# Rounding and rescaling of the feed-forward gated products moved to POOL, with the quantiser's buffers split in two that alternate

## The chip, the cores and the metric

The kernel runs on one core of a Trainium2 chip. The metric is the device time of one execution in microseconds (us); lower is better. The engines are PE (TensorE), DVE (VectorE), ACT (ScalarE), POOL (GpSimd) and SP, which only issues transfers.

## The reference, cut to what matters

A two-layer decoder with post-layer-norm over x of 32 sequences of 64 tokens, width 128, all float32: self-attention, cross-attention and a feed-forward network with FP4 quantisation (layer 0), then a linear-attention block, causal cross-attention and a mixture of eight experts (layer 1). The change touches the feed-forward network of layer 0 alone:

```python
def fp4_quant_dequant(x):            # blocks of 16 along the last dim
    scale = jnp.max(jnp.abs(xb), axis=-1, keepdims=True) / 6.0
    scale = jnp.maximum(scale, jnp.float32(1e-12))
    xn = xb / scale
    idx = jnp.searchsorted(_MID, jnp.abs(xn))
    q = _GRID[idx] * jnp.sign(xn) * scale
...
gate = fp4_linear(x, w_gate); up = fp4_linear(x, w_up)      # 128 -> 352
out = fp4_linear(silu(gate) * up, w_down)                   # 352 -> 128
x = _layernorm(x + out)
```

## The kernel before, in words

The 2048 tokens are four chunks of 512. Two chunks are in work at once, as streams s0 and s1 with buffers of their own; a loop of two passes covers all four. Within a stream the tokens lie in four tiles of 128. Each engine's program for one stream is a Python generator (`network`), and `weave` merges the generators of the two streams by a table of turn counts, `ORDER[engine]`. So each engine executes one fixed list, written ahead of time, in which s0 is some steps ahead of s1; an instruction whose wait isn't met holds everything behind it on that engine.

I write s0.2 for tile 2 of stream s0. In `ffn` a tile goes this way:

- PE multiplies the transposed tile with the gate and up weights (L630, two banks of PSUM). ACT takes the Silu of the gate (L931), DVE multiplies it with the up part into `hq` (L1252), the gated product, 128x352.
- DVE quantises `hq` in place, in nine steps of `quantize`: block maximum (L1051), scale (L1054), reciprocal (L1057), product with the reciprocal into `v` (L1060, `s_work`), exponent mask into `e` (L1064), `e` made into a rounding constant (L1067), then `v + e` (L1070), `v - e` (L1073), and `v` times the block's scale back into `hq` (L1076). `v`, `e`, the maximum and the reciprocal have one buffer for each stream, so a tile waits for the one before it (`hq_here`).
- PE transposes `hq` (L640), ACT copies it (L938), PE multiplies with the down weights (L620), DVE adds the residual and takes mean and variance (L1084, L1087, L1090), POOL makes 1/std in two small instructions (L1512 and the power L1515), DVE normalises into `x` (L1095).
- `hq` itself has two buffers. PE's list has for a tile: down product of tile u-2, gate and up of tile u, transposes of tile u-1.

The quantiser is also used for x ahead of the network (`quantize_x`, 128x256 pieces, L610 turns the result) and for the weights once. Then comes the linear block: L458 turns x, L944/L945 copy it, taps L1277/L1281, statistics L1288/L1293, POOL's L1521 and the power L1525 on 128x4, L1299 normalises, L652 turns it back, L663 and L664 multiply.

Of the kernel before, what the change touches and what calls it, by code (L numbers as in the profile page):

```python
# [23 lines left out]
I32 = mybir.dt.int32  # L24
U32 = mybir.dt.uint32
ALU = mybir.AluOpType
ACT = mybir.ActivationFunctionType
AX = mybir.AxisListType.X
# [3 lines left out]
P = 128  # L32
TILES = 4
# [9 lines left out]
FFN, FFN_PAD, BLOCK = 352, 384, 16  # L43
# [30 lines left out]
def steps(*names):  # L74
# [40 lines left out]
    "pool": (  # L115
        1, 1, 4, 1, 2, 2, 2, 1, 1, 5, 4, 2, 4, 6, 6, 2, 2, 2, 2, 6, 2, 2, 9, 9, 4, 2, 4, 6, 8, 8,),
}
# [32 lines left out]
def decoder(nc, x_in, ctx_in, mats_in, cols_in, fp4_gu_in, fp4_d_in, fc1_in, fc1b_in, fc2_in, bp_in, bo_in,  # L150
            router_in, wg_in, wu_in, eb_in, wo_in, bout_in, tables_in, cmask_in, identb_in, out):
    with ExitStack() as ctx:
# [18 lines left out]
        def signal(name):  # L171

            s = sem(name)
            cleared.append(s)
            return s
# [27 lines left out]
        def stream(k):  # L203
# [836 lines left out]
        def _(dve):  # L1040
# [195 lines left out]
            def ffn(h):  # L1236
                yield
                yield from quantize_x(h, 1)
                for u in range(TILES + 3):
# [6 lines left out]
                    if u < TILES:  # L1246
                        t = u
                        yield
                        dve.wait_ge(h.silu_here, t + 1)
                        if t >= 2:  # L1250
                            dve.wait_ge(h.hq_turned, t - 1)
                        dve.tensor_tensor(h.hq[:, t % 2, 0:FFN], h.sg[:, t % 2, :], h.ps[:, 1, 0:FFN], ALU.mult).then_inc(h.hidden, 1)  # L1252
                        yield
                        dve.wait_ge(h.hidden, t + 1)
                        if t:
                            dve.wait_ge(h.hq_here, t)
                        else:
                            dve.wait_ge(h.ffn_x, 2)
                        h3 = h.hq[:, t % 2, 0:FFN].rearrange("p (b k) -> p b k", k=BLOCK)
                        ins = yield from quantize(h, h3, h3, FFN // BLOCK, h.fq, 8 * (t + 2))  # L1260
                        ins.then_inc(h.hq_here, 1)

# [244 lines left out]
        def _(pool):  # L1507
# [19 lines left out]
            def residual(h, sub, bias):  # L1527
                yield
                for t in range(TILES):
# [3 lines left out]
                                   ALU.add).then_inc(h.resid_here, 1)  # L1533

            def norms(h, sub):
                for t in range(TILES):
                    yield from rstd(h, sub, t)

            def network(h):
                yield from norms(h, 0)  # L1540
                yield from residual(h, 1, bp)
                yield from norms(h, 1)
                yield from norms(h, 2)
                yield from block_rstd(h, 0)
# [98 lines left out]
```

## Time and profile before

| what | us |
|---|---|
| median of 3 runs (lowest, highest) | 846.2 (846.08, 848.11) |
| the profiled execution | 849.09 |
| its span on the core | 847.3 |
| DVE busy in the span | 559.9 |
| PE busy in the span | 663.4 |
| POOL busy in the span | 94.3 |

The profiled execution is longer than its span by 1.8 us of start and end, and stands 2.9 us above the median of the runs. Busy shares are averages over all stages; the feed-forward network is one short stage in each of the two passes.

### The profile page before, as it was taken

The numbers are of one execution on the slowest core, as the hardware profiler recorded it, in microseconds if no ns is written. First come the engines' busy times: TensorE is split into PE (matmuls) and PEld (weight loads), VectorE is DVE, ScalarE is ACT, GpSimd is POOL, SyncE is SP. The second block draws the span as 40 slices with busy tenths as digits, with TensorE's granted clock in tenths as the row PEclk, the third lists the DMA queues.
The fourth block names the chain that finished last, engine by engine and source line by source line (L and its number), as shares of the span: only waits on it lengthen the run. The fifth ranks groups of instructions, "written<-read, shape, count | busy, mean of one in ns | idle before, by whom it ended". The sixth has DMA issues, their size and how long they took to land.

```text
span 847.3 us, 13277 instructions
## 1 busy us (share of the span) xinstructions
PE 663.4 (78%) x5081; PEld 440.5 (52%) x5081; DVE 559.9 (66%) x1492; ACT 350.0 (41%) x568; POOL 94.3 (11%) x224
## 2 busy tenths in 40 slices
PE   1788479675889797999957965876668969889995
PEld 0557347443454374566635753564435436646663
DVE  6476667889676664554547685678967656465555
ACT  0653535221766552322227443622238546332220
POOL 0002100202102101000020020021120130100002
PEclk9999769677799898999989995796969989899998
DMA  9000100000000000000000000000000000000000
GB/s 320 17 2 14 37 1 2 0 1 0 2 1 1 1 2 1 1 1 0 1 28 2 2 1 1 2 1 1 0 2 1 1 0 2 2 0 1 1 1 25
DMA packets 8867, 10.11 MB, mean 12 GB/s; under 512 B 1240, under 2 KB 7776, under 8 KB 8288
## 3 DMA queue, kind: packets, MB, share of 16 engines
q1 hardware_dynamic: 8800, 9.22, 3.2%
q8 instruction: 42, 0.69, 0.3%
q14 instruction: 25, 0.20, 0.1%
HBM read 8.17 MB, written 1.05 MB: 11 GB/s over the span
## 4 chain that ended last, share of the span: by engine, by line
PE 60%; DVE 22%; ACT 11%; issue 4%; POOL 1%; another core or an unknown queue 0%; DMA 0%; SPq 0%; POOLq 0%; DVEq 0%
PE ps L780 14%; PE ps L542 8%; PE ps L771 6%; PE ps L479 6%; PE ps L498 5%; PE ps L465 2%; PE ps L725 2%; PE ps L730 2%; ACT s_k L857 2%; ACT s_probs L899 1%; DVE s_work L1060 1%; PE ps L553 1%; DVE s_r L1084 1%; PE ps L510 1%; ACT s_v L840 1%
## 5 line engine op out<-in xcount | busy, mean ns | idle before, releaser
L1011 ACT ACTIVATE s_k<-ps,eb 128x512 f32<-128x512 f32 x64 | 44.0, 687 | 136.0 <-PE ps L780 135.9
L1512 POOL TENSOR_TENSOR s_rs<-s_mv,eps 128x1 f32<-128x1 f32 x96 | 19.1, 201 | 640.1 <-DVE s_mv L1090 460.2
L1114 DVE TENSOR_REDUCE s_row_max<-ps 128x16 f32<-128x1024 f32 x48 | 58.6, 1221 | 46.8 <-PE ps L498 46.8
L1447 DVE SCALAR_TENSOR_TENSOR s_pT<-ps,eb,s_k 128x512 f32<-128x512 f32 x64 | 48.0, 749 | 57.0 <-ACT s_k L1011 53.7
L542 PE MATMUL ps<-s_v,s_pT 128*64 128x108 f32 x1536 | 82.0, 261 | 2.0 <-ACT s_headsT L890 1.7
L542 PEld LDWEIGHTS ps<-s_v,s_pT 128*64 128x64 f32 x1536 | 73.5, 138 | 11.9 <-issue 11.4
L879 ACT ACTIVATE s_pT<-ps 128x512 f32<-128x512 f32 x96 | 56.9, 595 | 51.0 <-PE ps L479 49.5
L479 PE MATMUL ps<-tabs,s_probs 128*128 128x128 f32 x384 | 64.8, 296 | 13.3 <-ACT s_probs L899 12.1
L771 PEld LDWEIGHTS ps<-wo,s_pT 128*128 128x128 f32 x512 | 61.7, 192 | 17.7 <-issue 12.4
L780 PE MATMUL ps<-s_xT,wg 128*128 128x512 f32 x128 | 69.5, 626 | 1.5 <-DVE s_pT L1447 1.1
L780 PE MATMUL ps<-s_xT,wu 128*128 128x512 f32 x128 | 68.9, 621 | 0.0
L498 PE MATMUL ps<-s_k,s_q 64*64 64x256 f32 x768 | 61.3, 444 | 8.9 <-ACT s_q L850 8.9
L771 PE MATMUL ps<-wo,s_pT 128*128 128x128 f32 x512 | 62.9, 276 | 3.1 <-DVE s_pT L1447 3.1
L479 PEld LDWEIGHTS ps<-tabs,s_probs 128*128 128x128 f32 x384 | 43.7, 148 | 35.6 <-ACT s_probs L899 17.1
L899 ACT ACTIVATE s_probs<-s_probs 128x1024 f32<-128x1024 f32 x48 | 50.4, 1054 | 26.1 <-DVE s_probs L1119 25.7
L1119 DVE TENSOR_TENSOR s_probs<-ps,s_row_max 128x1024 f32<-128x1024 f32 x48 | 58.7, 1223 | 1.5
L1515 POOL TENSOR_TENSOR s_rs<-s_rs,minus_half 128x1 f32<-128x1 f32 x96 | 52.9, 552 | 7.2
L1439 DVE SCALAR_TENSOR_TENSOR s_k<-ps,s_ew,s_k 128x128 f32<-128x128 f32 x128 | 36.0, 344 | 13.2 <-PE ps L771 13.2
L498 PEld LDWEIGHTS ps<-s_k,s_q 64*64 64x64 f32 x768 | 30.7, 154 | 25.2 <-ACT s_q L850 10.4
L780 PEld LDWEIGHTS ps<-s_xT,wu 128*128 128x128 f32 x128 | 25.4, 199 | 32.3 <-issue 32.3
L1129 DVE RECIPROCAL s_rden<-ps 128x16 f32<-128x16 f32 x48 | 12.2, 253 | 35.6 <-PE ps L542 35.5
L630 PE MATMUL ps<-gu_w,s_xT 128*128 128x352 f32 x64 | 29.9, 615 | 6.3 <-DVE s_hq L1252 5.8
(220 smaller groups left out, 1130.5 us busy)
## 6 DMA issues: line engine op xcount, KB each, us to landing
mats<-in_mats SPq DMA_DIRECT2D x1, 1216.0 KB, 8.7
s_cin<-in_ctx SPq DMA_DIRECT2D x4, 256.0 KB, 4.2
s_xin<-in_x SPq DMA_DIRECT2D x4, 256.0 KB, 4.6
wg<-in_wg SPq DMA_DIRECT2D x1, 1024.0 KB
wu<-in_wu SPq DMA_DIRECT2D x1, 1024.0 KB
wo<-in_wo SPq DMA_DIRECT2D x1, 1024.0 KB
out_x<-s_x SPq DMA_DIRECT2D x4, 256.0 KB, 2.4
fc<-in_fc SPq DMA_DIRECT2D x2, 256.0 KB
```

The lines of the kernel that those rows point to most:

```text
L479: ins = pe.transpose(h.ps[:, 2, tile(j)], h.probs[:, t % 2, 8 * part + 2 * j:8 * part + 2 * j + 2, :] .rearrange("p h k -> p (h k)"), ident)
L498: ins = pe.matmul(h.ps[S * b:S * b + S, half, 256 * side:256 * side + 256], h.q4[rows, side, S * sq:S * sq + S], h.k4[rows, sq, :, :].rear ...
L542: ins = pe.matmul(h.ps[S * b:S * b + S, 3, 18 * j:18 * j + WINDOW * (DK + 1)], h.pT[:, t % 2, j, S * b:S * b + S], h.v2_all[:, v0:v0 + WIN ...
L771: ins = pe.matmul(h.ps[:, 2, tile(t)], h.ehid[:, e % 2, m, tile(t)], wo[:, 2 * e + m, :], start=m == 0, stop=m == 1)
L780: ins = pe.matmul(h.ps[:, k, 0:TOK], w[:, n // 2, P * (n % 2):P * (n % 2) + P], h.xT[:, :], start=True, stop=True)
L879: act.activation(h.pT[:, t % 2, 4 * part:4 * part + 4, :].rearrange("p j q -> p (j q)"), h.ps[:, 2, :], ACT.Copy).then_inc(h.pT_here, 1)
L899: act.activation(h.probs[:, u % 2, :, :], h.probs[:, u % 2, :, :], ACT.Exp).then_inc(h.exped, 1)
L1011: act.activation(h.esg[:, n % 2, :], h.ps[:, 0, 0:TOK], ACT.Silu, bias=eb[:, 0, n:n + 1]).then_inc(h.e_silu, 1)
L1114: dve.tensor_reduce(h.row_max[:, t % 2, :], s3, AX, ALU.max).then_inc(h.max_here, 1)
L1119: dve.tensor_tensor(h.probs[:, t % 2, :, :], s3, h.row_max[:, t % 2, :].rearrange("p (h o) -> p h o", o=1).to_broadcast([P, H, S]), ALU.su ...
L1447: dve.scalar_tensor_tensor(h.ehid[:, (n // 2) % 2, n % 2, :], h.ps[:, 1, 0:TOK], eb[:, 1, n:n + 1], h.esg[:, n % 2, :], ALU.add, ALU.mult) ...
L1515: pool.tensor_tensor(h.rs[:, t % 2:t % 2 + 1], h.rs[:, t % 2:t % 2 + 1], minus_half[:, 0:1], ALU.pow).then_inc(h.rstd_here, 1)
```

## The change

The last three steps of the quantiser, for the gated products alone, become POOL instructions (`round_hidden`): add, subtract, and the product with the scale back into `hq`. DVE keeps the first six (`scale_hidden`). `v`, `e`, the maximum and the reciprocal now have two buffers for each stream, chosen by the tile's parity, placed in memory that the one buffer had (`hv`, `he`, `hmax`, `hrcp`). DVE's wait before a tile is for `hq_here` of the tile before the last, where it was for the last. POOL waits for DVE's sixth step by `scaled`; its own steps are chained by `rounded`. In POOL's generator the 1/std of a tile comes two tiles behind the rounding.

```diff
+            h.hv, h.he = placed(work, 0, 2, FFN), placed(work, QW, 2, FFN)
+            h.hmax, h.hrcp = (placed(t, 0, 2, FFN // BLOCK) for t in (h.qmax, h.qrcp))
...
                         dve.wait_ge(h.hidden, t + 1)
-                        if t:
-                            dve.wait_ge(h.hq_here, t)
-                        else:
+                        if t == 0:
                             dve.wait_ge(h.ffn_x, 2)
-                        h3 = h.hq[:, t % 2, 0:FFN].rearrange("p (b k) -> p b k", k=BLOCK)
-                        ins = yield from quantize(h, h3, h3, FFN // BLOCK, h.fq, 8 * (t + 2))
-                        ins.then_inc(h.hq_here, 1)
+                        if t >= 2:
+                            dve.wait_ge(h.hq_here, t - 1)
+                        yield from scale_hidden(h, t)
...
+            def scale_hidden(h, t):
+
+                h3, v, e, m, rc = hidden_parts(h, t)
+                c = 6 * t
+                dve.tensor_reduce(m, h3, AX, ALU.max, apply_absolute_value=True).then_inc(h.scaled, 1)
...
+                dve.tensor_scalar(e, e, 1.0, MAGIC, ALU.max, ALU.mult).then_inc(h.scaled, 1)
...
+            def round_hidden(h, t):
+                h3, v, e, m, _ = hidden_parts(h, t)
+                yield
+                pool.wait_ge(h.scaled, 6 * t + 6)
+                pool.tensor_tensor(v, v, e, ALU.add).then_inc(h.rounded, 1)
+                yield
+                pool.wait_ge(h.rounded, 2 * t + 1)
+                pool.tensor_tensor(v, v, e, ALU.subtract).then_inc(h.rounded, 1)
+                yield
+                pool.wait_ge(h.rounded, 2 * t + 2)
+                pool.tensor_tensor(h3, blocks_of(v), over_block(m), ALU.mult).then_inc(h.hq_here, 1)
...
-                yield from norms(h, 2)
+                for u in range(TILES + 2):
+                    if u >= 2:
+                        yield from rstd(h, 2, u - 2)
+                    if u < TILES:
+                        yield from round_hidden(h, u)
```

The turn counts of `ORDER["dve"]` and `ORDER["pool"]` change with it; the lists of PE and ACT stay as they were. A line or two of the tables, for their form:

```diff
-        10, 1, 1, 1, 2, 2, 4, 1, 1, 2, 5, 1, 3, 1, 3, 2, 2, 21, 3, 1, 1, 1, 1, 1, 1, 1, 1, 1, 1, 1, 4, 1,
+        10, 1, 1, 1, 2, 2, 4, 1, 1, 2, 5, 1, 3, 1, 3, 2, 2, 21, 3, 1, 1, 1, 1, 1, 1, 1, 1, 2, 2, 1, 1, 1,
```

What the tables make of it stands in the lists of each engine. First DVE, from the gated products of s0.3 and s1.1 to their last steps, before:

```order
L1252 TENSOR_TENSOR s0_hq<-s0_k4,ps 128x352
L1252 TENSOR_TENSOR s1_hq<-s1_k4,ps 128x352
...
L1067 TENSOR_SCALAR s1_work<-s1_work 128x352
L1073 TENSOR_TENSOR s0_work<-s0_work 128x352
L1070 TENSOR_TENSOR s1_work<-s1_work 128x352
L1076 TENSOR_TENSOR s0_hq<-s0_work,s0_qmax 128x352
L1073 TENSOR_TENSOR s1_work<-s1_work 128x352
L1084 TENSOR_TENSOR s0_r<-ps,s0_x 128x128
L1087 BN_STATS s0_st<-s0_r 128x6
L1076 TENSOR_TENSOR s1_hq<-s1_work,s1_qmax 128x352
```

The same place in the changed kernel, on to the residual sum of s0.3 (the second `s0_r` row):

```order
L1268 TENSOR_TENSOR s0_hq<-s0_k4,ps 128x352
L1268 TENSOR_TENSOR s1_hq<-s1_k4,ps 128x352
...
L1293 TENSOR_SCALAR s1_work<-s1_work 128x352
L1296 TENSOR_SCALAR s1_work<-s1_work 128x352
L1100 TENSOR_TENSOR s0_r<-ps,s0_x 128x128
...
L1268 TENSOR_TENSOR s1_hq<-s1_k4,ps 128x352
L1281 TENSOR_REDUCE s1_qmax<-s1_hq 128x22
L1284 TENSOR_SCALAR s1_qmax<-s1_qmax 128x22
L1100 TENSOR_TENSOR s0_r<-ps,s0_x 128x128
L1287 RECIPROCAL s1_qrcp<-s1_qmax 128x22
```

DVE's list is shorter by the three steps of each tile; the order of what is left is nearly that of before. The residual sum of s0.3 stands in the middle of the quantiser of s1.2.

Now POOL, in the changed kernel, for the pair s0.2 and s1.0 and then s0.3 and s1.1; before, it had only the `s_rs` instructions here:

```order
L1574 TENSOR_TENSOR s0_work<-s0_work 128x352
L1577 TENSOR_TENSOR s0_work<-s0_work 128x352
L1574 TENSOR_TENSOR s1_work<-s1_work 128x352
L1580 TENSOR_TENSOR s0_hq<-s0_work,s0_qmax 128x352
L1577 TENSOR_TENSOR s1_work<-s1_work 128x352
L1547 TENSOR_TENSOR s0_rs<-s0_mv,eps 128x1
L1580 TENSOR_TENSOR s1_hq<-s1_work,s1_qmax 128x352
L1550 TENSOR_TENSOR s0_rs<-s0_rs,minus_half 128x1
L1574 TENSOR_TENSOR s0_work<-s0_work 128x352
L1574 TENSOR_TENSOR s1_work<-s1_work 128x352
L1577 TENSOR_TENSOR s0_work<-s0_work 128x352
L1577 TENSOR_TENSOR s1_work<-s1_work 128x352
```

Two tiles are rounded in turn there: the last step of s0.2 stands behind the first of s1.0, and those of s0.3 and s1.1 (which follow these rows) behind all of the other steps.

Last, POOL around the last tile, s1.3. Before:

```order
L1521 TENSOR_TENSOR s0_nrs<-s0_nmv,eps 128x4
L1525 TENSOR_TENSOR s0_nrs<-s0_nrs,minus_half 128x4
L1512 TENSOR_TENSOR s1_rs<-s1_mv,eps 128x1
L1515 TENSOR_TENSOR s1_rs<-s1_rs,minus_half 128x1
```

and in the changed kernel:

```order
L1556 TENSOR_TENSOR s0_nrs<-s0_nmv,eps 128x4
L1574 TENSOR_TENSOR s1_work<-s1_work 128x352
L1560 TENSOR_TENSOR s0_nrs<-s0_nrs,minus_half 128x4
L1577 TENSOR_TENSOR s1_work<-s1_work 128x352
L1580 TENSOR_TENSOR s1_hq<-s1_work,s1_qmax 128x352
```

The power for the linear block of s0 now stands between the first and the second rounding step of s1.3.

## Rows read from the trace of the kernel before

**Rows 1.** The page's head: the span, then each engine's busy time

```profile
span 847.3 us, 13277 instructions
PE 663.4 (78%) x5081; PEld 440.5 (52%) x5081; DVE 559.9 (66%) x1492; ACT 350.0 (41%) x568; POOL 94.3 (11%) x224
```

**Rows 2.** Two stretches: length; PE, PEld, DVE, ACT, POOL busy us (instructions); TensorE clock

```profile
167.00:213.00 46.00, 29.03 (x112) 19.49 (x113) 41.69 (x131) 8.93 (x18) 6.98 (x16) 0.72 0.00 1
577.00:623.00 46.00, 27.44 (x112) 18.82 (x113) 42.13 (x133) 8.86 (x18) 7.70 (x18) 0.79 0.00 1
```

**Rows 3.** Groups by line: busy us, mean ns | idle us before

```profile
L1070 DVE TENSOR_TENSOR s_work<-s_work 128x352 f32<-128x352 f32 x16 | 8.3, 520 | 0.2
L1531 POOL TENSOR_TENSOR s_resid<-s_x,bp 128x512 f32<-128x512 f32 x4 | 5.1, 1280 | 7.3 <-DVE s_x L1095 7.3
L1512 POOL TENSOR_TENSOR s_rs<-s_mv,eps 128x1 f32<-128x1 f32 x96 | 19.1, 201 | 640.1 <-DVE s_mv L1090 460.2 <-DVE s_mv L1471 179.6
```

**Rows 4.** Timelines of POOL and DVE where both work: start us, length us

```profile
98.16 1.29 POOL L1531 TENSOR_TENSOR s_resid<-s_x,bp 128x512 f32<-128x512 f32 x1 [2.81 <-DVE s_x L1095]
98.36 1.17 DVE L1170 TENSOR_TENSOR s_work<-s_work 128x64 f32<-128x64 f32 x1
L1170 DVE TENSOR_TENSOR s_work<-s_work x24: 215/225/1173, 80.4 to 527.6; 128x64 f32<-128x64 f32 x24
85.10 1.27 POOL L1531 TENSOR_TENSOR s_resid<-s_x,bp 128x512 f32<-128x512 f32 x1 [0.83 <-DVE s_x L1095]
85.80 0.63 DVE L1187 TENSOR_SCALAR s_work<-s_work 128x64 f32<-128x64 f32 x1
L1187 DVE TENSOR_SCALAR s_work<-s_work x8: 184/193/626, 76.1 to 520.5; 128x64 f32<-128x64 f32 x8
187.31 0.53 DVE L1073 TENSOR_TENSOR s_work<-s_work 128x352 f32<-128x352 f32 x1
187.44 0.44 POOL L1512 TENSOR_TENSOR s_rs<-s_mv,eps 128x1 f32<-128x1 f32 x1 [7.98 <-DVE s_mv L1090]
208.65 1.30 POOL L1525 TENSOR_TENSOR s_nrs<-s_nrs,minus_half 128x4 f32<-128x4 f32 x1
222.48 1.02 POOL L1525 TENSOR_TENSOR s_nrs<-s_nrs,minus_half 128x4 f32<-128x4 f32 x1
```

**Rows 5.** Timeline of DVE in the network of the first pass

```profile
170.53 0.54 DVE L1067 TENSOR_SCALAR s_work<-s_work 128x352 f32<-128x352 f32 x2
172.31 0.53 DVE L1076 TENSOR_TENSOR s_hq<-s_work,s_qmax 128x352 f32<-128x352 f32 x1
...
179.75 0.52 DVE L1252 TENSOR_TENSOR s_hq<-s_k,ps 128x352 f32<-128x352 f32 x1 [1.19 <-ACT s_k L931]
...
185.43 0.52 DVE L1076 TENSOR_TENSOR s_hq<-s_work,s_qmax 128x352 f32<-128x352 f32 x1
...
188.45 0.94 DVE L1252 TENSOR_TENSOR s_hq<-s_k,ps 128x352 f32<-128x352 f32 x2
...
195.66 0.51 DVE L1076 TENSOR_TENSOR s_hq<-s_work,s_qmax 128x352 f32<-128x352 f32 x1
...
198.41 0.28 DVE L1084 TENSOR_TENSOR s_r<-ps,s_x 128x128 f32<-128x128 f32 x1
...
208.20 0.31 DVE L1067 TENSOR_SCALAR s_work<-s_work 128x352 f32<-128x352 f32 x1
...
209.66 0.53 DVE L1076 TENSOR_TENSOR s_hq<-s_work,s_qmax 128x352 f32<-128x352 f32 x1
```

**Rows 6.** Timeline of PE in the same stretch, with its waits

```profile
172.89 0.90 PE L640 MATMUL ps<-tabs,s_hq 128*128 128x128 f32 x3 [1.88 <-DVE s_hq L1076]
...
196.23 0.55 PE L640 MATMUL ps<-tabs,s_hq 128*128 128x128 f32 x3 [0.84 <-DVE s_hq L1076]
...
210.24 0.90 PE L640 MATMUL ps<-tabs,s_hq 128*128 128x128 f32 x3 [4.04 <-DVE s_hq L1076]
...
213.17 1.06 PE L652 MATMUL ps<-tabs,s_k 128*128 128x128 f32 x4
```

More of the change, by code:

```diff
@@ L108 @@
         1, 3, 1, 1, 17, 1, 1, 2, 10, 2, 1, 13, 3, 1, 14, 2, 2, 4, 2, 4, 1, 3, 1, 1, 2, 7, 4, 1, 2, 1, 2,
[6 rows of a table removed]
[6 rows of a table added]
     "pool": (
-        1, 1, 4, 1, 2, 2, 2, 1, 1, 5, 4, 2, 4, 6, 6, 2, 2, 2, 2, 6, 2, 2, 9, 9, 4, 2, 4, 6, 8, 8,),
+        1, 1, 4, 1, 1, 1, 1, 1, 1, 1, 2, 5, 4, 2, 3, 1, 1, 5, 10, 1, 1, 1, 1, 1, 2, 1, 1, 1, 1, 2, 1, 1, 3,
+        5, 1, 1, 1, 8, 2, 2, 9, 9, 4, 2, 4, 6, 8, 8,),
 }
@@ L313, in stream @@
             h.hidden = signal(name + "hidden")
+            h.scaled = signal(name + "scaled")
+            h.rounded = signal(name + "rounded")
             h.hq_here = signal(name + "hq_here")
@@ L384, in decoder, with blocks_of, over_block, hidden_parts @@
         spans = spans_of([s.num for s in cleared])
+        def blocks_of(v):
+            return v.rearrange("p (b k) -> p b k", k=BLOCK)
+        def over_block(m):
+            return m.rearrange("p (b o) -> p b o", o=1).to_broadcast([P, FFN // BLOCK, BLOCK])
+        def hidden_parts(h, t):
+            return (blocks_of(h.hq[:, t % 2, 0:FFN]), h.hv[:, t % 2, :], h.he[:, t % 2, :], h.hmax[:, t % 2, :],
+                    h.hrcp[:, t % 2, :])
         block = ctx.enter_context(nc.Block())
@@ L1254, in ffn @@
                         dve.wait_ge(h.hidden, t + 1)
-                        if t:
-                            dve.wait_ge(h.hq_here, t)
-                        else:
+                        if t == 0:
                             dve.wait_ge(h.ffn_x, 2)
-                        h3 = h.hq[:, t % 2, 0:FFN].rearrange("p (b k) -> p b k", k=BLOCK)
-                        ins = yield from quantize(h, h3, h3, FFN // BLOCK, h.fq, 8 * (t + 2))
-                        ins.then_inc(h.hq_here, 1)
+                        if t >= 2:
[6 more added lines that the diff above has]
+                yield
+                dve.wait_ge(h.scaled, c + 1)
+                dve.tensor_scalar(m, m, 1.0 / 6.0, 1e-12, ALU.mult, ALU.max).then_inc(h.scaled, 1)
+                yield
+                dve.wait_ge(h.scaled, c + 2)
+                dve.reciprocal(rc, m).then_inc(h.scaled, 1)
+                yield
+                dve.wait_ge(h.scaled, c + 3)
+                dve.scalar_tensor_tensor(blocks_of(v), h3, ABOVE_TIE, over_block(rc), ALU.mult, ALU.mult).then_inc(h.scaled, 1)
+                yield
+                dve.wait_ge(h.scaled, c + 4)
+                dve.tensor_scalar(e.bitcast(I32), v.bitcast(I32), 0x7F800000, None, ALU.bitwise_and).then_inc(h.scaled, 1)
+                yield
+                dve.wait_ge(h.scaled, c + 5)
+                dve.tensor_scalar(e, e, 1.0, MAGIC, ALU.max, ALU.mult).then_inc(h.scaled, 1)
             def ffn_weights(h):
@@ L1533, in residual @@
                                    ALU.add).then_inc(h.resid_here, 1)
+            def round_hidden(h, t):
+                h3, v, e, m, _ = hidden_parts(h, t)
+                yield
+                pool.wait_ge(h.scaled, 6 * t + 6)
+                pool.tensor_tensor(v, v, e, ALU.add).then_inc(h.rounded, 1)
+                yield
+                pool.wait_ge(h.rounded, 2 * t + 1)
+                pool.tensor_tensor(v, v, e, ALU.subtract).then_inc(h.rounded, 1)
+                yield
+                pool.wait_ge(h.rounded, 2 * t + 2)
+                pool.tensor_tensor(h3, blocks_of(v), over_block(m), ALU.mult).then_inc(h.hq_here, 1)
             def norms(h, sub):
```

10 rows, old and new, of the table ORDER are left out of this document.

## The prediction

> **What bounds the kernel now.** I first read the page's head: over the whole span PE is the busiest engine and DVE is at 66%, POOL at 11% [rows 1]. Such shares are means over stages, so I cut out the feed-forward network with the busy time by stretch. In the first pass it lies between 167 and 213 us: DVE is busy 41.7 of 46 us there and PE 29.0; in the second pass, at 577 to 623, it is the same picture [rows 2]. So in these two stretches DVE is the bound. The timeline of DVE shows the only idle time of size before a gated product (1.19 us at 179.75, waiting for the Silu) [rows 5]. PE's timeline shows what the quantiser costs downstream: PE stands for 1.88, 0.84 and 4.04 us until the last quantiser step of a tile is there, the last time for s1.3 [rows 6]. Two things matter therefore: how much work DVE has, and how long one tile takes from its gated product to its last quantiser step. The change makes the first smaller and the second longer.
>
> **What is taken off DVE.** Three steps for each of 16 tiles, 8 tiles in a pass. One kind is busy 8.3 us over 16 [rows 3] (the other two kinds are alike), so 48 instructions of 0.52 us. Ends overlap with the next start by some 0.09 us where the next doesn't depend on it (0.94 us for a pair [rows 5]), so about 0.45 us each is freed: 24 x 0.45 = 11 us in a pass, were DVE's list all that counts.
>
> **What one step costs on POOL.** The trace of before has no 352-wide instruction on POOL. Its nearest rows are 1.28 us for 128x512 and 0.201 us for 128x1 [rows 3]. A line through both gives 0.201 + 351/511 x 1.08 = 0.94 us. The bounds are DVE's own 0.52 us from below and the 512-wide 1.28 us from above. I take 0.94: both rows are additions on the same engine. Three chained steps with 0.08 us between them are then 3.0 us for a tile alone, against about 1.6 us on DVE.
>
> **What POOL and DVE do to each other.** This is the second unknown. At 98.16 us POOL ran a 128x512 addition for 1.29 us; a DVE product of 128x64 that began at 98.36 took 1.17 us and ended at 99.53, just behind POOL's end at 99.45. Its median is 0.225. A DVE scaling of 128x64 at 85.80 took 0.63 us (median 0.193) and ended at 86.43, POOL's addition at 86.37. The other way round, POOL's small addition at 187.44 took 0.44 us (mean 0.201) and ended at 187.88, behind a DVE step that ended at 187.84 [rows 3, 4]. So either engine can wait out the other's whole instruction. Bounds: nothing, or on each meeting the rest of the other's instruction, at most 0.94 us. I take the waits, for the DVE steps that have operands of the kind seen waiting (L1060, L1064, L1067, L1095 and the taps, all from SBUF).
>
> The Trainium skill, page "SBUF — State Buffer", section "Who interferes with whom", says that the pair of ports that DVE and GpSimd share is an exclusive lock, taken by a DVE operation with two SBUF inputs or in a 2-port mode, and that the later one blocks fully. The rows above agree (1.17 us in place of 0.225). It speaks against the change: the moved steps would not run beside DVE's remaining SBUF steps. By this rule the sum is the one with waits, 857; without it the sum is 851.
>
> **The walk through the first pass.** Lists of PE and ACT are unchanged and all four are in order, so I follow when the last quantiser step of each tile comes, and carry the delay.
>
> 1. s0.0. Its scale steps end at 170.9 (two instructions from 170.53). Before, the last step ended at 172.84 and PE went on at 172.89 [rows 5, 6]. Now 170.95 + 3.0 = 173.9, and some 0.3 us more for x's quantiser of s1, which is on DVE at the same time: +1.1 to +1.4. PE has the transposes of s1 and the gates of s0.2 and s1.0 behind it, and DVE was already idle for those at 179.75, so everything after is +1.4.
> 2. s0.2 and s1.0. Before, s0.2 ended at 185.95. Its L1076 began at 185.43 [rows 5], with L1070, L1073 and a product of s1.0 ahead of it, 1.4 us of starts; so its scale ended at 184.0, now at 185.4. POOL's addition waits 0.35 for that product of s1.0 and ends at 186.6, the subtraction at 187.6; in POOL's list s1.0's addition is next, which needs s1.0's own scale (187.7) and ends at 188.7; the last step of s0.2 ends at 189.6, +3.6. s1.0 follows at 191.8; before it ended some 2.6 us behind s0.2, now 2.2, so it is +3.2.
> 3. s0.3 and s1.1. Their gated products began at 188.45, and s1.1 ended at 196.17 [rows 5], 7.7 us. Now DVE is no longer behind: it begins at 188.7, needs 7.7 - 6 x 0.45 = 5.0 us for what it keeps and waits about 1.0 for POOL, so it is done at 194.7. POOL goes through the six steps in turn, and 4.4 us of them are left then. End 199.1, +2.9. Here the time that DVE was given is lost again: PE's list has the transposes of s1.1 before the down product of s0.3, so the residual sum of s0.3 (198.41 before) comes at 201.3, and DVE, whose list has that sum amid the quantiser of s1.2, stands from about 198 on.
> 4. s1.3. The +2.9 passes through the 1/std and x of s0, PE's gates and the gated product; with a tap of the linear block that waits for POOL the last scale step, 208.51 before, ends at 211.6, +3.1. On DVE the three steps ended at 210.19, 1.7 us later [rows 5]. On POOL they take 3 x 0.94 and the power of 1.02 us [rows 4] that now stands among them: 3.9 us. End 215.5, +5.3. PE waits with L640 (210.24) and, in order behind it, the turn back of s0 (213.17) [rows 6]; so both streams enter the linear block 5.3 us late. The chain there goes from engine to engine, and I find no cover.
>
> **The sum.** Two passes: 2 x 5.3 = 10.6. On the profiled execution that is 847.3 of span and 1.8 around it, 849.1 + 10.6 = 859.7; that execution stands 2.9 above the median of 846.2, so 846.2 + 10.6 = 856.8, say **857 us**.
>
> **Without the waits** between the engines: s0.0 ends +1.1, DVE regains the time up to s1.2, s1.1 ends +0.3, s1.3 ends 3.9 - 1.7 = 2.2 more: +2.5 in a pass, 851.
>
> **The rivals.**
> - *POOL's steps run beside DVE without waits* (851.2). For it: the steps that rows 4 show waiting are 64 wide, and how often 352-wide ones would meet is my own count. Against it: rows 4. Chance 0.2.
> - *More is lost than the walk counts* (864). PE stands more, and the granted clock is already 0.72 and 0.79 of 2.4 GHz as a mean of 1.2 and 2.4; between the two passes 0.07 of clock costs 29.03 - 27.44 = 1.6 us of PE time [rows 2]. Two such steps more are 3.2 us in a pass, of which about half lies on the path: +1.6. Or a POOL step costs more: 17 steps lie on the path (3, 5, 6, 3), so 0.1 us more each is 1.7 in a pass. Both together: 2 x 3.3 = 6.6 more. If it were 1.28 each the time would be 857 + 2 x 17 x 0.34 = 868. Chance 0.14.
> - *DVE's relief wins* (843.6). The stretch is bound by DVE, and 11 us of 42 leave it. If POOL's steps run without waits and are as short as DVE's 0.52, then nine of them in the no-wait walk's path (six of the pair, three of s1.3) save 9 x 0.42 = 3.8 us: 2.5 - 3.8 = -1.3 in a pass. It decides at 0.94 - 2.5/9 = 0.66 us for a step: below that, and with no waits, the kernel is faster. For it speaks only that the steady part is DVE-bound; against it the 1.28 us row. Chance 0.11.
> - *Nothing moves* (846): gain and loss cancel, which needs the waits absent and a step near 0.66 us. Chance 0.05.
>
> **How the numbers follow.** The walk as given has 0.5, and 857 is its time. A measurement of this kernel can tell about 0.3%, 2.5 us, from no change. Slower holds 0.5 + 0.2 + 0.14 = 0.84, less a little for the no-wait case ending within 0.3%: 0.81; same 0.07; faster 0.12. The range runs from just under the no-wait case to above the costlier one, 849 to 866, and leaves out the faster and the same case and the 1.28 us end.
>
> **What would show it.** Right: a POOL step of 352 near 0.94 us; DVE's L1290, L1293, L1296 of the changed kernel at times over 0.9 us, ending with POOL's instructions; DVE busy time counted with such waits hardly less in the stretch; longer idle of PE before L640 of s1.1 and s1.3; the stretch some 5 us longer in each pass and all others alike. Wrong: a POOL step under 0.66 us; no lengthened DVE steps; or a linear block that starts no later although s1.3 is late.

## The result, and the profile after

The changed kernel takes 858.25 us (median of 7 runs, 853.43 to 859.14) beside 848.05 us for the kernel before on the same chip (7 runs, 846.08 to 848.46). The ratio is 1.011 with a 95% interval of 1.0089 to 1.0132: slower by some 10 us. The profiled execution took 858.25 us, with a span of 856.4.

Span, then each engine's busy time, from the page's head:

```profile
span 856.4 us, 13273 instructions
PE 667.1 (78%) x5081; PEld 442.9 (52%) x5081; DVE 547.4 (64%) x1444; ACT 350.0 (41%) x568; POOL 135.1 (16%) x272
```

The reader compares these with [rows 1]. 48 instructions left DVE. At the 0.45 us that each frees they were 21.6 us, and its busy time fell by 12.5 only; most of the rest came back as longer instructions (below). 48 came to POOL and cost it 40.8 us. The two stretches of [rows 2], cut to where they now lie (columns as there):

```profile
171.00:219.00 48.00, 29.30 (x110) 19.92 (x111) 35.30 (x107) 8.92 (x18) 27.62 (x40) 0.69 0.00 1
583.00:632.00 49.00, 29.11 (x109) 19.84 (x110) 35.75 (x109) 8.92 (x18) 28.38 (x42) 0.70 0.00 0
```

DVE is no longer nearly full there (35 of 48 us), yet the stretch is longer. The moved steps, by group (busy us, mean ns | idle before), and two of DVE's remaining steps with the least, median and greatest length in ns:

```profile
L1574 POOL TENSOR_TENSOR s_work<-s_work 128x352 f32<-128x352 f32 x16 | 15.6, 977 | 23.6 <-DVE s_work L1296 23.4
L1577 POOL TENSOR_TENSOR s_work<-s_work 128x352 f32<-128x352 f32 x16 | 14.9, 936 | 0.6
L1580 POOL TENSOR_TENSOR s_hq<-s_work,s_qmax 128x352 f32<-128x352 f32 x16 | 12.5, 786 | 0.6
...
L1293 DVE TENSOR_SCALAR s_work<-s_work x16: 326/343/953, 174.0 to 625.1; 128x352 int32<-128x352 int32 x16
L1281 DVE TENSOR_REDUCE s_qmax<-s_hq x16: 461/516/520, 172.2 to 622.2; 128x22 f32<-128x352 f32 x16
```

The addition and the subtraction take some 0.93 us, the product with the block's scale 0.785. L1293 has a median of 0.34 us and a greatest length of 0.95. L1281, a reduction, never takes longer than 0.52. Where the long ones are, the timelines of DVE and POOL show (start us, length us), for s0.2 and s1.0:

```profile
187.44 0.51 DVE L1290 SCALAR_TENSOR_TENSOR s_work<-s_hq,s_qrcp 128x352 f32<-128x352 f32 x1
188.06 0.88 DVE L1293 TENSOR_SCALAR s_work<-s_work 128x352 int32<-128x352 int32 x1
...
189.06 0.88 DVE L1296 TENSOR_SCALAR s_work<-s_work 128x352 f32<-128x352 f32 x1
...
187.60 1.14 POOL L1574 TENSOR_TENSOR s_work<-s_work 128x352 f32<-128x352 f32 x1 [3.93 <-DVE s_work L1296]
188.82 0.93 POOL L1577 TENSOR_TENSOR s_work<-s_work 128x352 f32<-128x352 f32 x1
```

POOL's addition starts at 187.60 beside L1290 and takes 1.14 us, 0.2 more than its usual 0.93. DVE's L1293 starts at 188.06 while that addition runs, and it ends at 188.94 in place of 188.40, 0.20 us behind POOL's end at 188.74. L1296 then waits out POOL's subtraction in the same way (0.88 us at 189.06). This is what [rows 4] showed with other shapes.

The end of the stretch, for s1.3, on POOL and then PE; it answers to the last rows of [rows 5, 6]:

```profile
212.87 0.93 POOL L1574 TENSOR_TENSOR s_work<-s_work 128x352 f32<-128x352 f32 x1
213.75 1.02 POOL L1560 TENSOR_TENSOR s_nrs<-s_nrs,minus_half 128x4 f32<-128x4 f32 x1
214.74 0.93 POOL L1577 TENSOR_TENSOR s_work<-s_work 128x352 f32<-128x352 f32 x1
215.75 0.78 POOL L1580 TENSOR_TENSOR s_hq<-s_work,s_qmax 128x352 f32<-128x352 f32 x1
...
216.58 0.90 PE L656 MATMUL ps<-tabs,s_hq 128*128 128x128 f32 x3 [5.48 <-POOL s_hq L1580]
```

The four instructions take 3.66 us from start to end, and PE's wait behind them is 5.48 us where it was 4.04.

**A measure by stage.** Below, the *stretch* of a pass goes from the start of s0.0's gated product to the end of s1.3's last rounding step; a *relative* time is counted from that start. In the profiled execution of before it is 42.53 us in pass 1 and 41.32 in pass 2, and in the changed kernel 44.90 and 44.92. Together that is +6.0 us, while the spans differ by 9.1. The rest lies elsewhere: the first stretch starts at 167.66 before and at 171.63 now, although the code ahead of it is the same. The experiments had to say whether that belongs to the change. The stretch varies too: with the rounding on DVE it came out at 41.26 to 41.40 us in five passes and at 42.53 in one (the first of [rows 2], with a granted clock of 0.72 beside 0.79 in the second), so a difference of about 1 us seen in one pass alone says little.

### The profile page after: what moved, and what is told of

Read it like the earlier page. It is cut to its first block, busy times and chain, and to the rows that moved or that the text cites. A ratio compares the mean times of both kernels' runs of the same rounds, so it can differ in the third digit from the quotient of the medians.

```text
span 856.4 us, 13273 instructions
## 1 busy us (share of the span) xinstructions
PE 667.1 (78%) x5081; PEld 442.9 (52%) x5081; DVE 547.4 (64%) x1444; ACT 350.0 (41%) x568; POOL 135.1 (16%) x272
## 3 DMA queue, kind: packets, MB, share of 16 engines
HBM read 8.17 MB, written 1.05 MB: 11 GB/s over the span
## 4 chain that ended last, share of the span: by engine, by line
PE 60%; DVE 21%; ACT 10%; POOL 4%; issue 4%; DMA 0%; another core or an unknown queue 0%; SPq 0%; POOLq 0%; DVEq 0%
PE ps L796 13%; PE ps L558 8%; PE ps L787 6%; PE ps L495 6%; PE ps L514 5%; PE ps L481 2%; PE ps L741 2%; PE ps L746 2%; ACT s_k L873 2%; ACT s_probs L915 1%; PE ps L636 1%; PE ps L569 1%; DVE s_x L1111 1%; DVE s_r L1100 1%; PE ps L526 1%
```

## The experiments

The variants are built on one kernel in which a list says which tiles are rounded on POOL; the others are rounded on DVE, in the place in its order where they were before. Everything is computed unless the text says otherwise.

### The kernel before, once more

No edit.

> The kernel before once more, as a control. In this and the next runs I measure the stretch: from the start of the gated product of s0.0 to the end of the last quantiser step of s1.3, in each pass. It was 42.5 and 41.3 us in the trace of before and 44.9 and 44.9 in that of the changed kernel, +2.4 and +3.6, while the whole span grew by 9.1. Theory A (the change costs only its stretch, the rest of the 9.1 is TensorE clock that differs from execution to execution outside it): the stretch is 41.3 to 42.5 again, and the start of the first stretch, 167.7 before and 171.6 in the changed kernel, moves by up to 4 us although the code is the same. Theory B (the changed kernel also slows what lies ahead of the stretch): the start is 167.7 again, within 0.5.

Measured: 848.33 us, ratio 1.0004 (0.9978 to 1.003). In its profiled execution the stretch is 41.32 and 41.40 us, but the first one starts at 171.99: the same program that started it at 167.66 in another execution. So the 4 us ahead of the stretch are not the change's. How the two executions part stands in the busy time by stretch, here of the profiled execution shown in the rows of before and then of this one:

```profile
30.00:60.00 30.00, 25.73 (x282) 15.67 (x280) 21.95 (x26) 19.99 (x33) 0.00 (x0) 0.94 0.01 1
100.00:130.00 30.00, 20.08 (x180) 13.37 (x180) 17.64 (x35) 12.84 (x22) 0.00 (x0) 0.69 0.01 1
```

```profile
30.00:60.00 30.00, 25.93 (x270) 15.75 (x272) 21.30 (x25) 19.68 (x33) 0.00 (x0) 0.89 0.01 1
100.00:130.00 30.00, 17.39 (x121) 11.42 (x125) 17.45 (x38) 13.67 (x22) 1.29 (x1) 0.57 0.00 1
```

TensorE's granted clock is 0.94 and 0.69 in the first, 0.89 and 0.57 in the second, and PE gets through fewer instructions in the same time (180 and 121 in the second row). That the clock is what makes the later one late is not shown by this: the rows show the two going together, and nothing that sets off either.

### The buffers split, nothing moved

```
-ON_POOL = all eight tiles
+ON_POOL = ()
```

> Only the buffers are split; all three rounding steps of every tile are DVE instructions, in the order that the kernel before has. If the split alone gives or costs nothing: stretch 41.3 to 42.5, time within 0.3% of before. If the shared buffers had held the quantiser of the next tile back: stretch shorter by 1 us or more in a pass.

Measured: 848.8 us, ratio 1.002 (1.0003 to 1.0038); stretch 41.30 and 41.26 us. The split alone gives nothing: each tile's scaling starts after the tile before was rounded anyway.

### The last tile of a pass back on DVE

```
-ON_POOL = all eight tiles
+ON_POOL = all but (1, 3)
```

> The changed kernel, but s1.3, the last tile, is rounded on DVE. Its three steps and the power among them took 3.7 us on POOL and the three on DVE 1.7. Theory A (this tail is most of what the change costs): stretch 44.9 - 2.0 = 42.9 in both passes, time about 4 us under the changed kernel, near 852. Rival (the loss is the delay carried from the earlier tiles, as the prediction had it, 2.9 of 5.3 us): the time stays above 855 and PE still waits as long for s1.1.

Measured: 852.19 us, ratio 1.0034 (1.001 to 1.0059); stretch 42.90 and 42.86 us, 2.0 less than in the changed kernel in each pass. All earlier tiles stand where they stood (s1.2 ends at 35.48 and 35.46, in the changed kernel at 35.43 and 35.38). PE's wait is down to 3.42 us, from 5.48:

```profile
628.36 0.90 PE L668 MATMUL ps<-tabs,s_hq 128*128 128x128 f32 x3 [3.42 <-DVE s_hq L1305]
```

So the last tile alone carries 2.0 of the lengthening, and the other seven about 1.6. The rival, a time above 855, is out.

### The power behind POOL's steps

The power for the 1/std of the linear block is moved in POOL's order from between the first and second rounding step of s1.3 to behind the third:

```
-        ... 3, 5, 1, 1, 1, 8, 2, 2, 9, 9, ...
+        ... 3, 5, 1, 3, 1, 6, 2, 2, 9, 9, ...
```

> The changed kernel, but in POOL's list the power of s0's linear block stands behind all three rounding steps of s1.3, not behind the first. If the power of 1.02 us lies on the path: stretch 43.9 in place of 44.9 in both passes and 2 us less in all, since PE's turn back of s0 comes behind the last tile in any case. If the power was covered: 44.9 again.

Measured: 856.8 us, ratio 1.0106 (1.0084 to 1.0128). In pass 2 the stretch is 44.05 us, 0.87 less than in the changed kernel, and PE's wait 4.61 in place of 5.48. In pass 1 it is 45.60, but there the earlier tiles came late (s0.2's gated product at 13.06 in place of 12.20, s1.3's at 38.47 in place of 36.35); from s1.3's gated product on it is 7.13 us in place of 8.55. The power's 1.02 us is thus a real part of the tail, and in the total it can't be seen.

### The waits alone

All eight tiles are rounded on DVE as before. POOL does three steps of the same kinds and shapes at the same places, but on a scratch tile that nobody reads, so all that they can do is wait, make others wait and stand in POOL's own list:

```
+                v, e = scratch[:, 2 * h.k, :], scratch[:, 2 * h.k + 1, :]
                 pool.wait_ge(h.scaled, 6 * t + 6)
                 pool.tensor_tensor(v, v, e, ALU.add).then_inc(h.rounded, 1)
```

> All rounding stays on DVE (split buffers), and POOL executes beside it, at the place and from the signal it has in the changed kernel, three additions or products of the same shape on a scratch buffer that nobody waits for. Nothing is taken off DVE, so what the stretch grows by is what the two engines cost each other. Theory L (a DVE step with two SBUF inputs, or a scaling from SBUF, waits out POOL's whole instruction): some DVE steps of 0.52 and 0.34 us take 0.9 to 1.4, and the stretch grows from 41.3 by 4 to 8 us. Rival (they share nothing at this width): 41.3 and all DVE steps as before.

Measured: 872.21 us, ratio 1.0278 (1.0237 to 1.0319); stretch 51.35 and 51.32 us, 10 longer than with nothing on POOL and more than the 4 to 8 expected. DVE's busy time in a stretch goes from 38.9 to 50.0 us for the same 123 instructions. DVE and then POOL, around s0.0 and s0.1:

```profile
175.75 0.52 DVE L1301 TENSOR_TENSOR s_work<-s_work 128x352 f32<-128x352 f32 x1
176.18 0.41 DVE L1100 TENSOR_TENSOR s_work<-s_work 128x256 f32<-128x256 f32 x1
176.52 0.52 DVE L1304 TENSOR_TENSOR s_work<-s_work 128x352 f32<-128x352 f32 x1
177.07 1.13 DVE L1307 TENSOR_TENSOR s_hq<-s_work,s_qmax 128x352 f32<-128x352 f32 x1
178.12 0.51 DVE L1282 TENSOR_TENSOR s_hq<-s_k,ps 128x352 f32<-128x352 f32 x1
178.66 0.52 DVE L1313 TENSOR_REDUCE s_qmax<-s_hq 128x22 f32<-128x352 f32 x1
...
175.71 2.11 POOL L1611 TENSOR_TENSOR scratch<-scratch 128x352 f32<-128x352 f32 x1 [4.11 <-DVE s_work L1328]
```

POOL's addition starts at 175.71 and needs 2.11 us in place of 0.93, because DVE goes from one two-operand step to the next until 177.0. Then the addition has its turn and ends at 177.82, and DVE's L1307, begun at 177.07, waits for it (1.13 us in place of 0.52). But L1282, whose second operand is in PSUM, and the reduction L1313 run beside POOL at their usual 0.51 and 0.52. Counted from 165 to 245 and from 575 to 655 us (without rows that hold two instructions), the DVE steps that lie beside one of POOL's wide steps for over 0.1 us have these means beside those that are clear of them:

| DVE step | operands | clear | beside POOL |
|---|---|---|---|
| L1307, product, 352 wide | two in SBUF | 0.52 (4) | 1.06 (12) |
| L1322, scaling, 352 wide | two in SBUF | 0.52 (12) | 0.88 (4) |
| L1325, mask, 352 wide | one in SBUF | 0.34 (14) | 0.95 (2) |
| L1125, x of the norm, 128 wide | SBUF, a value a row | 0.33 (18) | 0.84 (6) |
| L1282, gated product, 352 wide | SBUF and PSUM | 0.51 (10) | 0.51 (2) |
| L1313, greatest of a block | one in SBUF | 0.51 (10) | 0.52 (2) |
| L1114, residual sum, 128 wide | PSUM and SBUF | 0.28 (12) | 0.28 (4) |
| L1117, norm statistics, 128 wide | one in SBUF | 0.28 (13) | 0.29 (8) |

So it is not "DVE" that waits for POOL but the steps with two operands in SBUF, and some with one (mask, x, and in the changed kernel the rounding constant L1296); those that read PSUM beside SBUF, the reductions and the statistics do not. The Trainium skill, page "SBUF — State Buffer", section "Who interferes with whom", states that the one that issues first has the shared pair of ports for its whole instruction, and that reductions never contend. The trace agrees in DVE's 1.13 us and in the reduction's 0.52; POOL's 2.11 us goes beyond one instruction, as three two-operand steps of DVE went through ahead of it.

### The three steps left out

The rounding steps are left out on both engines, so that the products go on unrounded and not rescaled:

```
-                dve.tensor_tensor(v, v, e, ALU.add) ...
-                dve.tensor_tensor(v, v, e, ALU.subtract) ...
-                dve.tensor_tensor(h3, blocks_of(v), over_block(m), ALU.mult) ...
```

> The three rounding steps of the gated products are left out altogether (the output is then not the quantised one); the last scaling step stands for the last step. This is the most that taking them off DVE could give. If DVE's list sets the stretch: 24 x 0.45 = 11 us less, 30.5 us in place of 41.3, time about 22 us below before. If PE's waits and chains between the engines set most of it: 34 to 37 us.

Measured: 830.91 us, ratio 0.9793 (0.9759 to 0.9827). The second stretch starts at 566.76, against 576.83 with the split alone; both first stretches start at 167.0. So the three steps are worth 10 us of a pass, of the 12.5 us that they keep DVE busy. Up to the last scaling step the stretch is 31.35 and 31.19 us, near the 30.5 that DVE's list alone would give and clear of the 34 to 37 of the rival. That is what a move would bring if the receiving engine cost nothing. As the changed kernel is 3.65 us a pass longer than before, POOL's latency and the waits together cost between 13 and 14 us a pass; no run separates the two.

### Half of the width on POOL

POOL rounds columns 0 to 175 of each tile; columns 176 to 351 are not rounded and not rescaled by anyone:

```
-                pool.tensor_tensor(v, v, e, ALU.add) ...
+                pool.tensor_tensor(v[:, 0:FFN // 2], v[:, 0:FFN // 2], e[:, 0:FFN // 2], ALU.add) ...
```

> The changed kernel, but POOL rounds only the first 176 of the 352 columns (the rest is left unrounded), so each POOL step should take 0.201 + 175/511 x 1.08 = 0.57 us in place of 0.93. If the length of a POOL step is what costs: the tail of s1.3 is 3 x 0.36 = 1.1 us shorter, s0.0 and the pairs earlier too, stretch 41 to 42.5, about that of before, so that 0.57 to 0.66 us would be the break-even of the prediction. If what costs is the hand-over itself (signals, order): above 43.5.

Measured: 843.41 us, ratio 0.9917 (0.988 to 0.9954); stretch 39.62 and 39.39 us, shorter than the 41 to 42.5 expected. Its groups on POOL:

```profile
L1609 POOL TENSOR_TENSOR s_work<-s_work 128x176 f32<-128x176 f32 x16 | 9.7, 606 | 28.3 <-DVE s_work L1326 28.2
L1612 POOL TENSOR_TENSOR s_work<-s_work 128x176 f32<-128x176 f32 x16 | 8.9, 564 | 0.6
L1615 POOL TENSOR_TENSOR s_hq<-s_work,s_qmax 128x176 f32<-128x176 f32 x16 | 7.7, 486 | 0.6
```

Three steps are 1.66 us here, about as long as DVE's three of 0.52. With the same latency on another engine the stretch is 1.8 us shorter than before (39.5 for 41.3): this is the gain of relief. With steps of 977, 936 and 786 ns it is 44.9. Between the two, a step's mean length goes from 0.552 to 0.900 us and the stretch from 39.5 to 44.9; on a straight line it is 41.3, no gain and no loss, at 0.552 + 0.348 x 1.8/5.4 = 0.67 us a step. (That is worked out from two points, not measured.) The shorter steps also hold DVE for less: where its mask waits for POOL it takes at most 0.58 us here, and 0.95 in the changed kernel. So the 5.4 us between the two are latency and waits together.

### Four tiles on POOL, and two

In the first, the tiles s0.1, s1.0, s1.1 and s1.2 are rounded on POOL; in the second only s1.1 and s1.2:

```
+ON_POOL = ((0, 1), (1, 0), (1, 1), (1, 2))
```
```
+ON_POOL = ((1, 1), (1, 2))
```

> Only s0.1, s1.0, s1.1 and s1.2 are rounded on POOL; s0.0, s0.2, s0.3 and s1.3, for which PE stands and waits, stay on DVE, with the split buffers. The two tiles of a pair are then rounded side by side. Expected from the traces: s0.0's last step at 5.2 as before (6.15 in the changed kernel), gated products of s0.3 and s1.1 at about 18.6 (20.0 before), s1.1's last step near 27, tail as before: stretch 40 to 41.3, time 0 to 3 us below before. If the waits between the engines eat the relief: 41.3 or more.

Measured: 849.52 us, ratio 1.0014 (0.9983 to 1.0044); stretch 40.58 and 42.16 us, together 82.74 against 82.56 (the split alone) and 82.72 (the kernel before, second execution) with all on DVE. No difference; the two passes lie 1.6 us apart, one inside the expected 40 to 41.3 and one outside.

> Only s1.1 (which goes beside s0.3) and s1.2 are rounded on POOL, the other six tiles on DVE. In the run with four tiles on POOL, from the end of s1.0's last step the stretch took 20.05 us in pass 2 against 21.28 to 21.4 before, while s0.1 and s1.0 on POOL cost 2.07 us up to there (22.11 against 20.04). Theory (POOL pays only where DVE has another stream's tile to round beside it): without those two the stretch is 20.04 + 20.05 = 40.1 us in place of 41.3, 2.4 us less for both passes: 845.8, a ratio of 0.997. Rival (the 1.2 us are a difference of TensorE's clock, which sets the gates and transposes between the tiles): stretch 41.0 to 41.5, ratio 0.999 to 1.001.

Measured: 848.47 us, ratio 1.0011 (0.999 to 1.0032); stretch 42.81 and 42.31 us. The theory's 40.1 was wrong, the rival's 41.0 to 41.5 too: it got longer. s1.2's gated product does start earlier (28.11 for 28.6), but the tile then takes 7.26 us to its last step, for 5.3 before. And s1.2's addition on POOL falls on the x of s0.3 on DVE, which PE turns for the linear block with the gates of s1.3 behind it in its order. DVE and PE in that run:

```profile
201.46 1.00 DVE L1123 TENSOR_SCALAR s_x<-s_r,s_mv,s_rs 128x128 f32<-128x128 f32 x1
...
202.52 0.33 PE L486 MATMUL ps<-tabs,s_x 128*128 128x128 f32 x1 [1.39 <-DVE s_x L1123]
```

A step of 0.33 us took 1.00, and PE stands for 1.39 us. What the run with four tiles gained behind s1.0 goes with s1.0 on POOL, by my reading: there DVE reaches s0.3 and s1.1 6.2 us behind s1.0's gated product, and 7.0 with s1.0 on DVE. It is not a saving that could be had alone. No mix that was tried beats the kernel before.

### Every tile shared by both engines

DVE rounds columns 0 to 175 and POOL columns 176 to 351; PE waits for both:

```
+                v, e = v[:, 0:FFN // 2], e[:, 0:FFN // 2]          (DVE)
+                v, e = v[:, FFN // 2:FFN], e[:, FFN // 2:FFN]      (POOL)
```

> Both engines round every tile: columns 0 to 175 on DVE, 176 to 351 on POOL, each three steps of half the width, and the PE waits for both. If the two worked side by side, a tile's rounding would take POOL's half alone, 0.61 + 0.56 + 0.49 = 1.66 us as in the run with half the width on POOL, against 1.56 on DVE before and 2.7 on POOL now: a stretch of some 41.5 us, a ratio of 1.000 to 1.002. If steps that read two operands in SBUF take turns, as the run with waits alone showed, DVE's three half steps of some 0.31 us come on top: 2.5 to 2.7 us a tile, and the stretch is 44 to 46 us, a ratio of 1.007 to 1.013.

Measured: 855.58 us, ratio 1.0101 (1.007 to 1.0131); stretch 44.18 and 45.28 us. The engines take turns. The groups (busy us, mean ns | idle before):

```profile
L1605 POOL TENSOR_TENSOR s_work<-s_work 128x176 f32<-128x176 f32 x16 | 12.4, 772 | 32.6 <-DVE s_work L1324 32.5
L1303 DVE TENSOR_TENSOR s_hq<-s_work,s_qmax 128x176 f32<-128x176 f32 x16 | 8.6, 539 | 0.3
L1300 DVE TENSOR_TENSOR s_work<-s_work 128x176 f32<-128x176 f32 x16 | 8.5, 530 | 0.3
```

A DVE step of 176 columns takes 0.33 us when it is clear of POOL, and 0.53 and 0.54 as a mean here; POOL's first takes 0.77 where it took 0.61 without DVE's halves. Splitting the work between these two engines gives none of the time that two engines should give.

### One buffer in place of two

```
-            h.hv, h.he = placed(work, 0, 2, FFN), placed(work, QW, 2, FFN)
+            h.hv, h.he = placed(work, 0, 1, FFN), placed(work, QW, 1, FFN)
-                        if t >= 2:
-                            dve.wait_ge(h.hq_here, t - 1)
+                        if t >= 1:
+                            dve.wait_ge(h.hq_here, t)
```

> The changed kernel with the split undone: one v, one e and one pair of block columns a stream, so that the scaling step of a tile waits until POOL's third step of the tile before it is done. In the changed kernel s0.2's scaling starts 0.8 us ahead of s0.1's last POOL step's end plus its three column steps, and s1.2's and s1.3's scaling come long after the POOL steps before them, since the PE works between. If the second buffer carries something: s0.1's scaling waits for s0.0's last step (some 1 us), s0.2's for s0.1's (none to 1 us), and the stretch is 45.5 to 47 us, the ratio 1.013 to 1.017. Rival (the PE's wait for the previous tile orders it anyway, as it did for the kernel with the split alone): 44.9 us, 1.009 to 1.011.

Measured: 861.11 us as the median of four runs, ratio 1.0184 (1.012 to 1.0247). The four fall in two pairs, 853.03 and 855.05 us at a mean granted clock of 0.900 and 0.892, and 867.17 and 867.41 at 0.876; why, is open. The upper pair can't be set beside the changed kernel's runs (853.43 to 859.14, at 0.885 to 0.897), and the lower one is no slower than they are, so the time shows no effect and the ratio says nothing. The size is taken from the stretch of the profiled execution, one of the lower pair. It is 45.86 and 46.60 us, together 2.6 more than in the changed kernel. The reduction of the next tile shows the wait, here for s0.1 (two later ones are of 1.24 and 1.34 us):

```profile
175.26 0.52 DVE L1281 TENSOR_REDUCE s_qmax<-s_hq 128x22 f32<-128x352 f32 x1 [1.32 <-POOL s_hq L1580]
```

By these stretches (one execution, 1.0 and 1.7 us) the second buffer is worth some 1.3 us of a pass once POOL rounds, and nothing while DVE does.

### The changed kernel once more

The same instructions in the same order.

> The changed kernel once more: the same instructions in the same order on every engine (only the names of two semaphores differ). Its own stretch, from the start of s0.0's gated product to the end of s1.3's last rounding step, should again be 44.9 us in both passes. Theory A (the change costs the stretches' lengthening, some 7 us for both, and the rest of the difference in the profiled executions is TensorE's clock ahead of the stretch, which moved by 4 us between two executions of the kernel before too): 855.5 to 858, a ratio of 1.008 to 1.011. Rival (something outside the stretch costs 2 to 3 us each time): the first stretch starts at 171.5 again and the ratio is at least 1.011.

Measured: 855.99 us (6 runs), ratio 1.0103 (1.0072 to 1.0134); stretch 44.96 and 44.90 us, as before. Its first stretch starts at 166.93, where the first execution had 171.63. With the run with the split alone this makes a pair whose openings agree (start 167.06). Busy time in the first stretch (the second is alike), first of the split alone, then of the changed kernel (columns as in [rows 2]):

```profile
167.06:208.36 41.30, 25.30 (x103) 17.10 (x103) 38.94 (x123) 8.37 (x17) 6.08 (x14) 0.79 0.00 0
```

```profile
166.93:211.89 44.96, 27.54 (x103) 18.48 (x103) 34.39 (x105) 8.43 (x17) 26.90 (x38) 0.70 0.00 1
```

The stretches differ by 3.66 and 3.64 us, together 7.3, and the spans (845.0 and 851.8) by 6.8. The pair whose openings were both late, the kernel before with 171.99 and the changed one with 171.63, gives 7.1 for the stretches and 6.5 for the spans. So all of the change's cost lies in the two stretches, and it is about 7 us. In the same rows DVE's busy time falls by 4.6 us a pass (the longer stretch takes in six instructions of other work), and PE's rises by 2.2 us for the same 103, at a clock of 0.70 in place of 0.79.

## Why the prediction was right, and where it was not

The time (857 predicted, 858.25 and 855.99 measured) and the sign were right, and so were the two mechanisms, POOL's longer steps and the waits between the engines. That the total came so near is in part luck. The change costs 7.1 to 7.3 us by the stretches, where the sum had 10.6: one term of it, the delay carried to s1.3, was mis-sized by a factor of nearly three. The total hides this, because the sum stood on 846.2, the median of three runs, where later medians of the kernel before are 847.6 to 849.2, and because the medians differ by 8.4 to 10.2 us where the stretches give 7.3. That remainder of 1 to 3 us I can't assign: the time ahead of the first stretch moves by 4 to 5 us between executions of one program, so it may be nothing but that.

**A POOL step.** Predicted 0.94 us from a line through two widths; measured 0.93 for the addition and the subtraction, and 0.785 for the product, which I had put at 0.94 too. At 176 columns the subtraction took 0.56, so (0.93 - 0.56)/176 = 2.1 ns a column: the line was right.

**The waits.** Predicted for steps with operands in SBUF, both ways. Right, and the run with waits alone shows them without the rest of the change (+10 us a pass, when DVE keeps all its steps). In the changed kernel nine steps of a pass are over 0.1 us longer than elsewhere, 4.3 us together: two additions of x's quantiser (1.05 and 1.03 us for 0.42), four scale steps of s1.0, s0.3 and s1.1, and the x of three norms. One of the signs named for this failed: DVE's busy time in the stretch was to be hardly less, and it fell from 38.9 to 34.4 us.

**s0.0.** Predicted +1.1 to +1.4; measured 6.14 relative for 5.16, +0.98. But "everything after is +1.4" was wrong: s0.2's gated product came at +0.53, since PE went through its 8 gates in 2.94 us in place of 3.39.

**s0.2 and s1.0.** Predicted +3.6 and +3.2; measured +2.69 (20.11 for 17.42) and +1.91 (21.90 for 19.99). The queue of POOL's steps is as walked: s0.2's product stands behind s1.0's addition. About 0.9 of the gap is the start, above.

**s0.3 and s1.1, the step that failed.** I let their gated products begin a little later than before (188.7 for 188.45) and their end carry +2.9 on to s1.3. DVE, rows of the split alone and then of the changed kernel once more:

```profile
186.98 0.94 DVE L1280 TENSOR_TENSOR s_hq<-s_k,ps 128x352 f32<-128x352 f32 x2
...
197.03 0.28 DVE L1112 TENSOR_TENSOR s_r<-ps,s_x 128x128 f32<-128x128 f32 x1
```

```profile
186.31 0.94 DVE L1280 TENSOR_TENSOR s_hq<-s_k,ps 128x352 f32<-128x352 f32 x2
...
197.54 0.28 DVE L1112 TENSOR_TENSOR s_r<-ps,s_x 128x128 f32<-128x128 f32 x1
```

The products begin 0.5 us *sooner* (19.38 relative for 19.92): DVE had six steps of s0.2 and s1.0 less ahead of them. The residual sum of s0.3, which I had 2.9 us late, is 0.6 later (30.61 for 29.97). In between PE took up the rest of the delay, as its wait there had been long: I had named a longer idle of PE before the transposes of s1.1 as a sign, and it shrank, with that for s0.3, from 3.01 and 0.84 us to 0.35 and 0.20. PE, the split alone and then the changed kernel once more:

```profile
189.01 1.35 PE L658 MATMUL ps<-gu_w,s_xT 128*128 128x352 f32 x4
193.37 0.55 PE L668 MATMUL ps<-tabs,s_hq 128*128 128x128 f32 x3 [3.01 <-DVE s_hq L1305]
195.42 2.77 PE L648 MATMUL ps<-d_w,s_k 128*128 128x128 f32 x12
```

```profile
192.53 2.47 PE L658 MATMUL ps<-gu_w,s_xT 128*128 128x352 f32 x4
195.35 0.55 PE L668 MATMUL ps<-tabs,s_hq 128*128 128x128 f32 x3 [0.35 <-POOL s_hq L1615]
196.48 1.68 PE L648 MATMUL ps<-d_w,s_k 128*128 128x128 f32 x12
```

s1.1's last step was late by 1.47 (29.11 relative for 27.64), half of what I had. And the 12 down products behind it took 1.68 us in place of 2.77, while the gates ahead had lost the same 1.1 us. The windows around the two (busy us as in [rows 2]; the number after POOL's is the granted clock), the split alone and then the changed kernel:

```profile
188.90:190.50 1.60, 1.46 (x7) 0.69 (x5) 1.57 (x7) 0.10 (x1) 0.00 (x0) 1.00 0.00 0
195.40:198.20 2.80, 2.80 (x16) 2.80 (x14) 2.53 (x11) 0.49 (x1) 1.35 (x4) 0.50 0.00 0
```

```profile
192.40:195.10 2.70, 2.60 (x6) 1.14 (x5) 1.14 (x5) 0.06 (x1) 2.70 (x4) 0.56 0.00 0
196.40:198.20 1.80, 1.80 (x17) 1.67 (x15) 0.95 (x6) 0.52 (x2) 0.95 (x2) 1.00 0.00 0
```

With nothing moved, the gates run at 2.4 GHz and the down products, behind PE's waits of 3.01 and 0.84 us, at 1.2. In the changed kernel PE's 3.02 us wait comes earlier, for s0.2, the gates run at 1.2 GHz nearly throughout (0.56), and the down products, with no long wait just ahead of them, at 2.4. I had carried a delay through waits and clock as if both were fixed.

**s1.3.** The carried delay at its gated product is +1.04 us (36.41 for 35.37), where I had +2.9 to +3.1. Most of it is one step, the x of s0.3, beside POOL's addition for s1.2. The split alone and then the changed kernel:

```profile
199.12 0.35 DVE L1123 TENSOR_SCALAR s_x<-s_r,s_mv,s_rs 128x128 f32<-128x128 f32 x1
```

```profile
199.63 1.01 DVE L1123 TENSOR_SCALAR s_x<-s_r,s_mv,s_rs 128x128 f32<-128x128 f32 x1
```

Then +0.60 to the first rounding step, which I did not have (DVE waits 0.47 us for PE's convolution L673, which came late, with 1.65 us for the six down products ahead of them in place of 0.94). Then the tail: from the first rounding step to the end 3.66 us for 1.64, +2.02, where I had 2.2; the run with the last tile on DVE gives 2.0 as well. 1.04 + 0.60 + 2.02 = 3.66, for 5.3 predicted.

**The tail has no cover.** Right: from the end of a stretch to the start of the next it is 368.25 us in the changed kernel, for 368.7 in the profiled execution of before, and from the second one's end to the end of the span 226.7 for 227.1.

**The rivals.** "DVE's relief wins" put the point from which it decides at 0.66 us a step without waits; the half-width run, at 0.55 us and with its waits, is faster, and a line to the whole width crosses at 0.67. It was the right mechanism with the wrong size of step. "More is lost than the walk counts" named TensorE's clock; PE is busy 2.2 us a pass longer at the lower clock (25.3 to 27.5); at s1.3 up to 0.6 of it lies on the path (above), and how much of the rest fell in time in which PE would have waited was not measured.

## What to carry to other kernels

Before moving steps to an idle engine, take the latency of one tile through them on both engines, and find the waits in which its consumer already stands: relief of a busy engine brings only what is left after that latency (1.8 us a pass here at equal latency, -3.6 at 1.7 times). Look at which of the steps left behind have two SBUF operands or are plain copies with a scalar, since those and the moved ones take turns. And do not carry a delay through a consumer's long wait as if it were a fixed sum: the wait shortens first.

## What the runs showed that I had not expected

- The same program starts its first feed-forward stretch up to 5 us earlier or later from one execution to another (166.93 and 171.63 for the changed kernel, 167.66 and 171.99 for the one before), with a granted clock of 1.00 or 0.94 against 0.89 at 30 to 60 us. Spans a few us apart can't be compared without looking at where they part.
- POOL's product with a value a block, 352 wide, takes 0.785 us, and an addition of two full operands 0.925.
- POOL's addition took 2.11 us in place of 0.93 behind a row of DVE's two-operand steps: the wait is not bounded by one instruction of the other engine.
